# A gated linear attention stage: state decay, residual and the two widest score levels done by ScalarE and PE sums in place of VectorE

### What does this kernel compute?

```python
def _L0_attn_a_ref(x, wq, wk, wv, wo, wg1, wg2, norm_w):
    q = jax.nn.silu(x @ wq); k = jax.nn.sigmoid(x @ wk); v = x @ wv
    f = 1.0 - k
    sign_f = jnp.sign(f4 - 0.5)
    theta = jnp.cumsum(sign_f, axis=1) * PI
    qr = concat([q4 * cos(theta), q4 * sin(theta)]); kr = the same of k4
    # scan over time: S = S * exp(log f)[..., None] + kt * vt ; o = (qt * scale) @ S
    out = _gla_scan(qr, kr, v4, concat([log f, log f]))
    out = out * jax.nn.sigmoid(x @ wg1 @ wg2)
    out = (out - mu) * rsqrt(var + 1e-5) * norm_w
    return out @ wo

x = x + _L0_attn_a_ref(_layernorm(x), ...)      # 8 x 1024 x 256
x = x + _L0_ffn_ref(_layernorm(x), ...)         # FP4-quantised, 256 -> 704 -> 256
x = x + _L0_attn_b_ref(_layernorm(x), ...)      # causal, 16 heads of 16
x = x + _L0_ffn_ref(_layernorm(x), ...)
```

### Which lines change?

- `next_state` moves from VectorE to ScalarE and TensorE: ScalarE scales the old state by the decay into `faded`, TensorE adds `faded` to the new sum with a matmul by the identity, and ScalarE copies the sum back.
- The residual: TensorE adds the rows of x to the output projection with a matmul by the identity, and ScalarE copies the sum to x.
- Levels 5 and 6 (blocks of 32 and 64 rows): TensorE computes only the valid blocks, straight to their partitions, and ScalarE copies them without a mask.
- The running sum of a tile starts from the last column of the tile before it; the small copy to `turns` goes.

```diff
+DIRECT = (5, 6)
...
+        faded = sb("faded", [P, 2, HEADS_A, P])
...
+        def direct_blocks(i):
+            L = LEVELS[i]
+            at = (LEVELS[i] - LEVELS[DIRECT[0]]) * HEADS_A
+            bank = score_ps[:, 1, at:at + HEADS_A * L].rearrange("p (h n) -> p h n", h=HEADS_A)
+            return [(first, bank[first:first + L, :, :]) for first in range(0, P, 2 * L)]
         def halves(ap, L):
...
                 if j >= 1:
-                    dve.wait_ge(done["turns"], j)
+                    dve.wait_ge(done["turn"], j)
                 for hd in range(HEADS_A):
+                    before = turn[:, (p - 1) % DEEP, hd, P - 1:P] if j >= 1 else turns[:, j % BATCH, hd:hd + 1]
                     last = V.tensor_tensor_scan(turn[:, p, hd, :], sign[:, j % 2, hd * P:(hd + 1) * P],
-                                                ones[:, :], turns[:, j % BATCH, hd:hd + 1], ALU.add,
-                                                ALU.mult)
+                                                ones[:, :], before, ALU.add, ALU.mult)
                 last.then_inc(done["turn"], 1)
...
-                dve.wait_ge(done["turn"], j + 1)
-                V.tensor_copy(turns[:, j % BATCH, :], turn[:, p, :, P - 1]).then_inc(done["turns"], 1)
                 dve.wait_ge(done["flip"], j + 1)
...
                 V.bn_aggr(omv[:, p, :], ostats[:, p, :]).then_inc(done["omoments"], 1)
-            def next_state(j, p):
-                dve.wait_ge(done["state_sums"], j + 1)
-                for s, kept in ((0, state), (1, state_s)):
-                    for hd in range(HEADS_A):
-                        last = V.scalar_tensor_tensor(
-                            kept[:, j % BATCH, hd, :], kept[:, j % BATCH, hd, :],
-                            products(p, NL)[:, hd:hd + 1], u_ps[:, s, hd, :], ALU.mult, ALU.add)
-                last.then_inc(done["state"], 1)
-            def add_output(j):
-                dve.wait_ge(done["out"], j + 1)
-                V.tensor_tensor(x[:, j, :], x[:, j, :], out_ps, ALU.add).then_inc(done["x"], 1)
...
-                if there(t - 3):
-                    add_output(t - 3)
...
-                    take_level(t - 1, p_late, 5)
...
-                if last and hands_on(t - 2):
-                    next_state(t - 2, p_last)
...
-                    take_level(t - 1, p_late, 6)
...
+            def output_added(j):
+                act.wait_ge(done["out"], j + 1)
+                A(x[:, j, :], out_ps, ACT.Copy).then_inc(done["x"], 1)
+            def fade_state(j, p):
+                act.wait_ge(done["prod%d" % NL], j + 1)
+                act.wait_ge(done["state"], j)
+                for s, kept in ((0, state), (1, state_s)):
+                    for hd in range(HEADS_A):
+                        last = A(faded[:, s, hd, :], kept[:, 0, hd, :], ACT.Copy,
+                                 scale=products(p, NL)[:, hd:hd + 1])
+                last.then_inc(done["faded"], 1)
+            def next_state(j):
+                act.wait_ge(done["state_sums"], j + 1)
+                act.wait_ge(done["o_sum"], j + 1)
+                A(state[:, 0, :, :], u_ps[:, 0, :, :], ACT.Copy)
+                A(state_s[:, 0, :, :], u_ps[:, 1, :, :], ACT.Copy).then_inc(done["state"], 1)
+            def take_direct(j, p, i):
+                L = LEVELS[i]
+                act.wait_ge(done["scores%d" % i], j + 1)
+                for first, bank in direct_blocks(i):
+                    last = A(att[first:first + L, p, :, first + L:first + 2 * L], bank, ACT.Copy)
+                last.then_inc(done["att%d" % i], 1)
             def weights_out(n):
...
                 before, after = TURN_GROUPS.get(t, ([], []))
+                if there(t - 3):
+                    output_added(t - 3)
                 if t == FIRST_TURN_SLOT + 2:
...
                     angles(t + 1, p_next)
+                if late:
+                    take_direct(t - 1, p_late, 5)
                 if there(t + 2):
...
                     normed_out(t + 2, (p + 2) % DEEP)
+                if last and hands_on(t - 2):
+                    next_state(t - 2)
                 if nxt:
                     output_gate(t + 1, p_next)
+                if late:
+                    take_direct(t - 1, p_late, 6)
                 if last:
...
                     output_out(t - 2, p_last)
+                if late and t - 1 >= 1 and hands_on(t - 1):
+                    fade_state(t - 1, p_late)
                 if late and hands_on(t - 1):
...
             in_slots(slot, -2, tiles + 2, DEEP)
+            output_added(tiles - 1)
...
                 pe.wait_ge(done["ks%d" % i], j + 1)
+                if i in DIRECT:
+                    for first, bank in direct_blocks(i):
+                        for hd in range(HEADS_A):
+                            k = slice(hd * P + first, hd * P + first + L)
+                            q = slice(k.stop, k.stop + L)
+                            mm(bank[:, hd, :], kk[:, p, k], qq[:, p, q], start=True, stop=False)
+                            last = mm(bank[:, hd, :], ks[:, p, k], qs[:, p, q], start=False, stop=True)
+                    last.then_inc(done["scores%d" % i], 1)
+                    return
                 for hd in range(HEADS_A):
...
                 pe.wait_ge(done["vb"], j + 1)
+                if j >= 1:
+                    pe.wait_ge(done["faded"], j)
                 for hd in range(HEADS_A):
                     s = slice(hd * P, (hd + 1) * P)
-                    mm(u_ps[:, 0, hd, :], kT[:, p, s], v[:, p, s], start=True, stop=True)
-                    last = mm(u_ps[:, 1, hd, :], ksT[:, p, s], vb[:, p, s], start=True, stop=True)
+                    mm(u_ps[:, 0, hd, :], kT[:, p, s], v[:, p, s], start=True, stop=j == 0)
+                    if j > 0:
+                        mm(u_ps[:, 0, hd, :], ident[:, :], faded[:, 0, hd, :], start=False, stop=True)
+                    last = mm(u_ps[:, 1, hd, :], ksT[:, p, s], vb[:, p, s], start=True, stop=j == 0)
+                    if j > 0:
+                        last = mm(u_ps[:, 1, hd, :], ident[:, :], faded[:, 1, hd, :], start=False, stop=True)
                 last.then_inc(done["state_sums"], 1)
...
                 for k in range(KD):
-                    last = mm(out_ps, oT[:, p, k, :], w["o"][:, k, :], start=k == 0, stop=k == KD - 1)
-                last.then_inc(done["out"], 1)
+                    mm(out_ps, oT[:, p, k, :], w["o"][:, k, :], start=k == 0, stop=False)
+                mm(out_ps, ident[:, :], x[:, j, :], start=False, stop=True).then_inc(done["out"], 1)
```

More of the change, by code:

```diff
@@ L1146, in _ @@
             in_slots(slot, -2, tiles + 2, DEEP)
-            add_output(tiles - 1)
             dve.wait_ge(loads["masks"], 2 * 16)
```

### Where does the old version spend its time?

How to read it: one execution, slowest core, us unless ns; L and a number is a source line. 1 busy time by engine, 2 the same in 40 slices (tenths; PEclk the granted TensorE clock), 3 DMA queues, 4 the chain that set the end, 5 groups by cost and what they waited for, 6 DMA issues and landing times. The chain is left out here.

```text
span 623.5 us, 8436 instructions; the slowest of 8 cores (612.4 to 623.5 us)
## 1 busy us (share of the span) xinstructions
PE 488.0 (78%) x2642; PEld 321.3 (52%) x2642; DVE 425.0 (68%) x1028; ACT 219.3 (35%) x499; POOL 271.4 (44%) x408
## 2 busy tenths in 40 slices
PE   4566987788895798996840629999999987799986
PEld 3465886677873465664520314443443325466653
DVE  2779999988654879885670707897678523987641
ACT  3443432442132111332550015557466762112110
POOL 3677887887533566887340300000000113565340
PEclk9677777886576989996985759999999998988875
DMA  8920000000002000000089790000000000000000
GB/s 229 233 49 1 1 2 1 1 1 1 2 1 68 1 1 0 2 0 1 16 178 138 158 119 2 2 2 1 2 1 2 1 1 2 1 9 18 9 17 17
DMA packets 15772, 20.08 MB, mean 32 GB/s; under 512 B 1328, under 2 KB 14512, under 8 KB 15664
## 3 DMA queue, kind: packets, MB, share of 16 engines
q1 hardware_dynamic: 14816, 16.39, 11.7%
q0 software_dynamic: 912, 3.15, 3.8%
HBM read 15.27 MB, written 4.19 MB: 31 GB/s over the span
## 5 line engine op out<-in xcount | busy, mean ns | idle before, releaser
L1899 DVE TENSOR_REDUCE att_maxes<-att_MX 128x1 f32<-128x512 f32 (+3 forms) x192 | 94.2, 550 | 51.5 <-PE att_MX L2039 44.8
L2012 ACT ACTIVATE att_PT<-att_ST 128x512 f32<-128x512 f32 (+3 forms) x192 | 83.6, 491 | 55.5 <-PE att_ST L2072 44.3
L2036 PE MATMUL att_MX<-att_KT,att_QT 128*128 128x512 bf16 (+3 forms) x192 | 62.7, 349 | 22.9 <-DMA att_KT<-att_spread 18.6
L2069 PE MATMUL att_ST<-att_QT,att_KT 128*128 128x512 bf16 (+3 forms) x192 | 62.0, 336 | 17.8 <-DMA att_QT<-att_max_rows 15.2
L661 PE MATMUL ffn_shared_ps<-wdT,ffn_hqT 128*128 128x256 f32 x192 | 56.6, 444 | 1.9 <-ACT ffn_hqT L536 1.9
L1477 PE MATMUL gla_score_ps<-gla_qq,gla_kk 128*128 128x64 f32 x224 | 50.4, 356 | 8.3 <-POOL gla_ks L1192 5.9
L1975 POOL TENSOR_TENSOR x_all<-x_all,att_w_bo 128x256 f32<-128x256 f32 x8 | 5.8, 725 | 116.6 <-DVE x_all L1934 116.4
L1477 PEld LDWEIGHTS gla_score_ps<-gla_qq,gla_kk 128*128 128x128 f32 x224 | 47.8, 265 | 13.1 <-issue 7.3
L661 PEld LDWEIGHTS ffn_shared_ps<-wdT,ffn_hqT 128*128 128x128 f32 x192 | 40.7, 221 | 20.0 <-issue 10.5
L559 PE MATMUL ffn_gate_ps<-wgT,ffn_xqT 128*128 128x352 f32 x128 | 47.2, 517 | 0.9 <-ACT ffn_xqT L542 0.9
L559 PE MATMUL ffn_up_ps<-wuT,ffn_xqT 128*128 128x352 f32 x128 | 47.6, 498 | 0.0
(11 more groups left out here) (222 smaller groups left out, 1170.9 us busy)
## 6 DMA issues: line engine op xcount, KB each, us to landing
att_spread<-att_part SPq DMA_DIRECT2D x2, 1536.0 KB, 12.4
att_KT<-att_spread SPq DMA_DIRECT2D x6, 256.0 KB, 16.7
att_KT<-att_spread POOLq DMA_DIRECT2D x6, 256.0 KB, 19.9
att_KT<-const_fills SPq DMA_DIRECT2D x1, 1024.0 KB, 12.8
att_QT<-const_fills SPq DMA_DIRECT2D x1, 1024.0 KB, 7.5
out<-x_all SPq DMA_DIRECT2D x8, 128.0 KB, 1.7
x_all<-x SPq DMA_DIRECT2D x1, 768.0 KB, 10.6
att_QT<-att_spread SPq DMA_DIRECT2D x1, 768.0 KB, 9.6
```

The lines of the kernel that those rows point to most:

```text
L1899: VE.tensor_reduce(maxes[:, ph, hh, i % HALF_TILES, half:half + 1], MX[:, u % UNIT_RING, 0:unit_keys(i, half)[0]], AX.X, ALU.max).then_inc ...
L2012: A(PT[:, m % 2, hh, cs:QHALF], ST[:, (GROUP * m + hh) % SCORE_RING, cs:QHALF], ACT.Exp, scale=SCALE_B).then_inc(done["exp"], 1)
L2036: last = mm(MX[:, u % UNIT_RING, 0:keys], QT[:, PHASES[ph][0], h, at:at + P], KT[:, h, k_first:k_first + keys], start=True, stop=not masked)
L2069: last = mm(ST[:, n % SCORE_RING, cs:QHALF], KT[:, h, kt * P:(kt + 1) * P], QT[:, qh, h, cs:QHALF], start=True, stop=not diag)
```

### How long did it take before?

| | |
|---|---|
| time, median of 3 runs | 620.35 us (617.83 to 628.35) |
| the profiled execution's own time | 625.34 us |
| span of the profiled core (core 1) | 623.5 us |
| spans of the 8 cores | 612.4 to 623.5 us |
| busy over the span | PE 488.0, DVE 425.0, POOL 271.4, ACT 219.3 us |
| granted TensorE clock, core 1 | 0.837 of full speed |

### What happened to the run time?

The edit cost 2.3% of the run time.

The changed kernel takes 633.97 us (median of 4 runs, 631.33 to 634.98), the kernel before, run beside it, 619.93 us. The ratio is 1.0232, with a 95% interval of 1.0182 to 1.0281: 2.3% slower, where 617 us, with a range of 607 to 627, had been forecast.

What follows compares the result with a forecast made beforehand. VectorE, busy 15.5 of 16 us in the first stage's middle slots, looked like the limit, alternating with TensorE. Middle slots -2 to -5 us, first slots -2, last slots about +2: net about -3, 617 us, range 607 to 627.

Steps and rivals of the forecast that it cites:

- takes its new 3 us without setting the end: First stage, middle slots: ScalarE, busy 4.6 of 16 us, takes on 3 us of new work without delaying the end.
- The strongest way to end slower: All eight tiles: TensorE gets 2 us more per slot at the low clock, 632 us; over 2% slower had chance 0.08.
- The identity passes for the state as the main price of the change: TensorE, gapless stretch: four f32 identity matmuls, up to 0.36 us each, estimated to add 1 to 1.4 us per slot.
- five slots at -1.5 + 1.2 us: First stage, five middle slots: each gains 1.5 us of VectorE's lead and pays 1.2 us for added TensorE matmuls.
- -2 to -5 us: First stage: total forecast for the five middle slots, with VectorE's remaining waits shortened a little.
- shortened a little: Middle slots: VectorE's remaining waits were to shrink slightly; no separate size was given.
- a stretch in which TensorE has no gap: Middle slots, diagonal to level-2 scores: TensorE runs almost gapless for about 11 us; only 1.5 us per slot is recoverable.
- 2 us in the first slots: First slots of the first stage: VectorE also leads there, so the change was to give -2 us.
- these two terms: First stage: VectorE's lead taken back, 1.5 us per slot in five middle slots, and 2 us in the first slots.
- The direct levels as about neutral: First stage, TensorE's gapless stretch: computing the direct levels was to cost or gain about nothing.
- the residual's matmul, some 0.4 us, as free: First stage, TensorE: the identity matmul for the residual, some 0.4 us, was to fall into TensorE's slack.
- The slots were taken to repeat every 16 us: First stage: the middle slots were said to repeat every 16 us, the window used for the engines' busy times.

### Why was the prediction wrong?

The main cause: the decay product of a tile on VectorE waits for ScalarE's copy of the state of the tile three back, and this copy was put in ScalarE's program behind work that waits for later steps of TensorE. VectorE then stood still for 22.4 to 26.2 us per core, up to 5.9 us at a time, where its own state update had waited 0.9 us. With the copy moved ahead of that work and nothing else altered, the kernel took 616.26 us (ratio 0.9931 to before) in place of 633.97 (1.0232). With the decay product waiting for TensorE's sums in place of the copy it took 623.46 us (1.0049). With the wait kept and TensorE's identity passes for the state left out it still took 633.26 us (1.0200).

The two profiled cores add up. From 20 us to the eighth residual VectorE was busy for 141.1 and idle for 30.7 us before (core 1, to 191.8 us), and busy for 129.5 and idle for 58.8 us after (core 6, to 208.3 us). The change took 11.6 us of work off it and added 28.1 us of waiting, 26.2 of them at the decay product; the difference is the 16.5 us by which this core is later.

Point by point:

- ScalarE, busy for 4.6 of 16 us, "takes its new 3 us without setting the end": this is the step that failed. It looked at how full ScalarE is, not at what stands ahead of the new work there. In one slot of the changed kernel (core 6) the sums were finished at 116.30 us. ScalarE was idle until 118.85 us, since its next instruction waited for a later projection of TensorE, and began to copy the sums at 120.02 us; VectorE was idle for 5.89 us behind it. The kernel and the diff had all of it: `decays` kept its wait for the state of the tile three back, and that state's producer moved from VectorE itself, just ahead in the same program, to another engine's queue. The Trainium skill, in "Trainium Architecture — The Big Picture", section "Inside one NeuronCore", says that each engine has its own instruction stream and that they synchronize only through semaphores. The trace agrees: as long as the state update and the decay product were both VectorE's, the decay product was held up for 0.1 us in the whole stage.
- The strongest way to end slower was seen in TensorE's passes, up to 2 us more per slot at the low clock, for 632 us. That is near the measured 633.97 us, and for the wrong reason. The identity passes for the state, left out with the wait for ScalarE's copy kept, gave back 0.3% only (1.0232 to 1.0200), and the granted clock of the middle slots had not fallen (0.83 from 80 to 140 us after, 0.79 to 0.81 from 79.7 to 143.7 us before).
- The identity passes for the state as the main price of the change, 1 to 1.4 us a slot: they measured 12.4 us in six tiles on core 6, 2.1 us a tile. The 0.36 us that the price was taken from is the mean of one record, and a float32 matmul has two. Once VectorE waits for the sums and no longer for ScalarE's copy, leaving them out moves the ratio from 1.0049 to 1.0001, some 3 us on the slowest core, with intervals that overlap a little, and 10 us at the end of the first stage on the mean core. The sign was right, the passes were priced too low, and the size hangs on which core ends last.
- The sum itself: five slots at -1.5 + 1.2 us give -1.5 us. The step from there to "-2 to -5 us" rests on waits "shortened a little", which had no price, and in the changed kernel the waits grew.
- The removed work lies beside a stretch in which TensorE has no gap, so that only 1.5 us per slot of it, and 2 us in the first slots, can be taken back: half right. Without the wait for ScalarE's copy and without the state's identity passes the mean core starts its eighth residual 9.0 us earlier than before (191.8 to 182.8), close to the 9.5 us of these two terms, but the time equals that of the kernel before (1.0001), since two or more cores do not share the gain. With the state update left on VectorE the rest of the change gave 0.4%. That the sizes agree on the mean core does not show that this was the mechanism.
- The direct levels as about neutral and the residual's matmul, some 0.4 us, as free: no loss was seen, since the kernel with both of them and the state on VectorE has a ratio of 0.9962. The residual's matmul itself measured 6.2 us in eight tiles, 0.8 us each.
- The slots were taken to repeat every 16 us: that was an average over the short last slots too. On core 1 of the kernel before, the residual adds start at 79.7, 100.4, 120.2, 136.8 and 156.4 us, 16.6 to 20.7 us apart; after the change, on core 6, the first five lie 18.2 to 23.8 us apart (82.9, 105.3, 127.1, 150.9, 169.1). It made the windows shorter than the real slot, but did not set the sign.

### What carries over to other kernels?

When an instruction moves to another engine, follow the semaphore that it raises: list who waits for it, and then what stands ahead of it in the new engine's program and what that waits for. A half-idle engine can be the latest of all, because a queue in program order is as late as its latest wait; here one call, the state copy on ScalarE moved ahead of three others, was worth 3% of the whole kernel (ratio 1.0232 to 0.9931). And a buffer's release should hang on the last read of the buffer, not on a later event that happened to cover it: ScalarE's scaled copy of the state had taken over that read, and the old wait stayed. Waiting for TensorE's sums, which come behind the scaled copy, was worth 1.7% (1.0232 to 1.0049).

### What did the runs show of the hardware?

In the first stage cores with the same program part ways, and TensorE's granted clock parts with them. These are windows of one execution of the changed kernel in which the decay product waits for TensorE's sums, core 0, then core 7:

```profile
core 0: us, PE busy (x) PEld busy (x) DVE busy (x) ACT busy (x) POOL busy (x), PEclk, DMA share, GB/s
80.00:84.00 4.00, 1.62 (x13) 1.50 (x14) 4.00 (x9) 2.12 (x6) 2.95 (x5) 0.95 0.00 0
84.00:88.00 4.00, 3.33 (x20) 2.93 (x21) 3.93 (x15) 0.42 (x1) 3.40 (x6) 0.50 0.01 2
88.00:92.00 4.00, 4.00 (x30) 3.81 (x29) 1.71 (x6) 1.03 (x3) 2.10 (x6) 0.50 0.01 4
```

```profile
core 7: us, PE busy (x) PEld busy (x) DVE busy (x) ACT busy (x) POOL busy (x), PEclk, DMA share, GB/s
80.00:84.00 4.00, 2.73 (x34) 2.54 (x34) 3.29 (x13) 0.42 (x1) 3.65 (x9) 1.00 0.01 2
84.00:88.00 4.00, 4.00 (x39) 3.72 (x34) 3.93 (x12) 1.27 (x5) 3.70 (x9) 1.00 0.02 4
88.00:92.00 4.00, 3.97 (x36) 3.56 (x34) 3.97 (x12) 3.94 (x12) 3.81 (x8) 1.00 0.00 0
```

Core 0, whose TensorE did 1.62 us of work from 80 to 84 us and stood idle for 2.40 us before the diagonal at 82.38 us, then runs at 0.50 of the clock, 1.2 GHz, for 8 us; core 7, with 2.73 us of work in the same stretch and no idle over 1.09 us in it, stays at 1.00, 2.4 GHz. It falls later, to 0.57 from 116 to 120 us, behind a stretch of 4 us with 1.82 us of work. Core 7 starts its eighth residual at 184.8 us and ends its span at 602.3 us, core 0 at 199.3 and 621.2 us. The Trainium skill, in "TensorE: Matmul & The Clock Gate", section "What's actually happening", has the clock at one of two levels by how busy the engine has been of late; 0.50 and 1.00 here agree. How much of the 14.5 us between the two cores is the clock's doing, and how much made the clock fall, no run separates.

Since the time is that of the slowest core, such a gain shows only when the last core has it too. The changed kernel with the wait for the sums and without the state's identity passes has a mean core span 9.8 us shorter than the kernel before (605.4 against 615.2 us, over the runs that its ratio is taken from) and the same time (ratio 1.0001). The one with the earlier state copy has five cores at 602.6 to 605.4 us and three at 612.9 to 613.6 us in its profiled execution; from 20 to 190 us the clock was 0.87 on core 0, one of the five, and 0.79 on core 4, the slowest. What puts a core on one side or the other was not tried.
